# Gathering an expert's token rows as quarter rows and transposing them on VectorE

### Which function is being tuned?

```python
xn = layernorm(x)                                  # x: (8, 2048, 1024) f32, one batch element per core
y  = x + attention(xn) + ffn(xn)
# attention: 8 heads, low-rank q and kv (32), rotary part 32, softmax over 2048 keys
# ffn(xn): a router picks 2 of E = 8 experts per token
g = relu(einsum('btd,edf->btef', xn, wg))          # D = 1024, FF = 2048
p = einsum('btd,edf->btef', xn, wp)
all_out = einsum('btef,efd->bted', g * p, wo)
expert_out = sum(take_along_axis(all_out, topk_idx) * topk_gates)
ffn = xn + expert_out
```

### Which lines change?

For experts 1 to 7 a row is gathered as four quarter rows of 512 bytes. A gather now fills 128 partitions with the four quarters of 32 tokens (quarter a on partitions 32a to 32a+31), so an expert takes 17 gathers instead of 5, one behind each of the column blocks 1 to 13 of the up stage and two behind each of 14 and 15. The indices (four times the row plus the quarter) come from 16 small f32 matmuls and one VectorE operation in the first block of expert 0. VectorE then transposes 32x32 blocks from the gathered tile straight into `xT`, tile 0 ahead of the down stage, the others behind its row tiles 0 to 3. The order of features over partitions in `xT` stays the same. TensorE's transposes and their PSUM slots are gone for these experts; expert 0 keeps the old way. The scratch `rs` of the 32-row tile moves into `qt`, with a wait ahead of the copy that next writes `qt`.

```diff
--- before.py
+++ after.py
@@ -31,7 +31,7 @@
 NW = 12
 
 
-KB, KR, KT, KE, KV, KP, KI, KO, KD, KW = 0, 1, 9, 10, 34, 50, 51, 179, 307, 339
+KB, KR, KT, KE, KV, KP, KI, KO, KD, KA, KW = 0, 1, 9, 10, 34, 50, 51, 179, 307, 339, 340
 KF = KW + 768
 
 BF = ml_dtypes.bfloat16
@@ -94,7 +94,7 @@
 LWFT = 5
 
 JORD = (0, 4, 1, 2, 3)
-XAT = ((0,), (1,), (2, 3), (4,), ())
+XAT = ((1,), (2,), (3,), (4,), ())
 
 GFT = ((1, 2, 3, 4, 5), (10, 11, 12, 13, 14))
 
@@ -194,6 +194,8 @@
                 use(("CB", 0), (0, 1, 2))
             if e == 0 and ft == LWFT:
                 use(("LW", 0), (0, 1, 2))
+            if e == 0 and ft == 0:
+                use(("LQ", 0), (0, 1, 2))
             for i in projected(e, ft):
                 use(("Y", i), (0, 1, 2))
         if by_rows(e):
@@ -204,10 +206,6 @@
                 use(("H", e), (0, 1, 2))
             if q == 2 and next_unit(e) is not None:
                 use(("Q", next_unit(e)), (0, 1, 2))
-            if e + 1 < E:
-
-                for j in XAT[q]:
-                    use(("X", e + 1, j), [k for k in ((0, 1, 2, 3) if q >= 2 else (0, 1, 2)) if k != where[("O", e, q)]])
     return where, before
 
 
@@ -240,7 +238,9 @@
     if k == "RK":
         return "v_t", 20
     if k == "LS":
-        return "v_ls", 3
+        return "v_ls", 4
+    if k == "LQ":
+        return "v_ls", 5
     if k == "LW":
         return "v_wl", 1
     if k == "W":
@@ -324,7 +324,10 @@
 
         yg = [S["yg"][:, j, :] for j in range(4)]
         yg.append(S["moe"][:, 16 * CAP + 5 * D:16 * CAP + 5 * D + 2 * D].bitcast(F32))
-        rs = S["moe"][0:64, 16 * CAP:16 * CAP + 2 * D].bitcast(F32)
+        rs = S["qt"][0:64].rearrange("p a b c -> p (a b c)").bitcast(F32)
+        xsq = S["moe"][:, 16 * CAP:16 * CAP + 17 * 256].rearrange("p (b d) -> p b d", b=17)
+        l4 = S["moe"][:, 16 * CAP + 7 * D:16 * CAP + 7 * D + 320].bitcast(I32)
+        dxq = dxn.rearrange("t (a d) -> (t a) d", a=4)
         WO = S["yg"].rearrange("p a b -> p (a b)").bitcast(BF16).rearrange("p (c d) -> p c d", d=D)
         xin = ring[:, 3:11, :].rearrange("p a b -> p (a b)").bitcast(F32).rearrange("p (s d) -> p s d", s=XSLOTS)
         xbk = [S["xT"][:, :, 0:512], ring[:, 2, :].rearrange("p (c t) -> p c t", c=8)]
@@ -488,11 +491,18 @@
                     g.dma_start(out=dst.rearrange("p (f d) -> p f d", f=4),
                                 in_=src.rearrange("(f p) d -> p f d", p=128)).then_inc(m["w%d" % i], 16)
 
+            def gather_quarters(e, b):
+                if b == 0 and e == 1:
+                    g.wait_ge(m["t_x"], 5)
+                    g.wait_ge(m["v_ls"], 5)
+                if b == 0 and e >= 2:
+                    g.wait_ge(m["v_x"], 5 * e)
+                c = (b % 4) * 40 + 5 * e + b // 4
+                off = bass.IndirectOffsetOnAxis(ap=l4[:, c:c + 1], axis=0)
+                g.indirect_dma_start(out=xsq[:, b, :].bitcast(I32), out_offset=None, in_=dxq, in_offset=off
+                                     ).then_inc(m["xs%d" % (b // 4)], 16)
+
             def gather_x(e, j):
-                if j == 0 and e >= 1:
-                    g.wait_ge(m["t_x"], 5 * e)
-                if j == 0 and e >= 2:
-                    g.wait_ge(m["v_ea"], 5 * (e - 2) + 2)
                 r = 128 if j < 4 else 32
                 off = bass.IndirectOffsetOnAxis(ap=S["lst"][0:r, 5 * e + j:5 * e + j + 1], axis=0)
                 g.indirect_dma_start(out=xsb[0:r, j, :].bitcast(I32), out_offset=None, in_=dxn, in_offset=off
@@ -501,7 +511,7 @@
             def gather_y(e, q):
 
                 if q == 0 and e == 0:
-                    g.wait_ge(m["t_gt"], 8)
+                    g.wait_ge(m["t_gt"], 9)
                 if q == 0 and e >= 1:
                     g.wait_ge(m["sc"], 80 * e)
                 if q == 0 and e in YB:
@@ -565,23 +575,24 @@
             for i in range(4, NW):
                 load_w(0, i)
             for e in range(E):
-                xft, yft = GFT
+                yft = GFT[1]
                 if e == 0:
-                    xft, yft = (1, 2, 3, 4, 5), (6, 7, 8, 9, 10)
+                    yft = (6, 7, 8, 9, 10)
                 if e == WE:
 
                     yft = (11, 12, 13, 14, 15)
                 if e == 6:
-                    xft, yft = GFT[1], GFT[0]
+                    yft = GFT[0]
                 for ft in range(16):
                     if ft == (8 if e else 11) and e < E - 1:
                         for i in range(4):
                             load_w(e + 1, i)
                     if e == WE and ft == 11:
                         g.wait_ge(m["t_wp"], 3)
-                    if ft in xft and e + 1 < E:
+                    if e + 1 < E and ft >= 1:
                         g.wait_ge(m["t_g"], 16 * e + ft)
-                        gather_x(e + 1, xft.index(ft))
+                        for b in ([ft - 1] if ft < 14 else [2 * ft - 15, 2 * ft - 14]):
+                            gather_quarters(e + 1, b)
                     if ft in yft:
                         g.wait_ge(m["t_g"], 16 * e + ft)
                         gather_y(e, yft.index(ft))
@@ -888,6 +899,15 @@
                                           start=(j == 0), stop=(j == 2 * NT - 1))
                         mm.then_inc(m["t_gt"], 1)
 
+            def quarter_lists():
+                k = take(("LQ", 0))
+                t.wait_ge(m["v_ls"], 4)
+                for b in range(4):
+                    for a in range(4):
+                        mm = t.matmul(pb[32 * a:32 * a + 32, k * 1024 + 40 * b:k * 1024 + 40 * b + 40],
+                                      S["eyef"][:, 32 * b:32 * b + 32], S["wl"], start=True, stop=True)
+                mm.then_inc(m["t_gt"], 1)
+
             def weight_lists():
                 k = take(("LW", 0))
                 t.wait_ge(m["v_pc"], 12)
@@ -1048,6 +1068,8 @@
                         out_weights(WFT.index(ft))
                     if e == WE and ft == CFT:
                         bias_everywhere()
+                    if e == 0 and ft == 0:
+                        quarter_lists()
                     if e == 0 and ft == LWFT:
                         weight_lists()
                     for i in projected(e, ft):
@@ -1063,10 +1085,7 @@
                         down(e, q)
                     if q == 2 and next_unit(e) is not None:
                         q_proj(next_unit(e))
-                    if e + 1 < E:
-                        for j in XAT[q]:
-                            x_tile(e + 1, j)
-                    elif q == 0:
+                    if e + 1 == E and q == 0:
                         range_flag()
 
             t.wait_ge(m["v_fl"], 1)
@@ -1393,6 +1412,13 @@
                 v.tensor_scalar(S["lz"], pb[:, o:o + 40], 0.0, float(2 * T), ALU.is_equal, ALU.mult).then_inc(m["v_ls"], 1)
                 v.wait_ge(m["v_ls"], 2)
                 v.scalar_tensor_tensor(S["lsts"], pb[:, o:o + 40], -1.0, S["lz"], ALU.add, ALU.add).then_inc(m["v_ls"], 1)
+                v.tensor_scalar(S["wl"], pb[:, o:o + 40], -1.0, 0.0, ALU.add, ALU.max).then_inc(m["v_ls"], 1)
+
+            def quarter_indices(k):
+                v.wait_ge(m["t_gt"], 8)
+                v.wait_ge(m["xw"], NT * 16)
+                v.tensor_scalar(l4, pb[:, k * 1024:k * 1024 + 160], 4.0, S["cf"][:, KA:KA + 1], ALU.mult, ALU.add
+                                ).then_inc(m["v_ls"], 1)
 
             def weight_pieces():
 
@@ -1422,7 +1448,7 @@
 
             def slot_weights(k):
 
-                v.wait_ge(m["t_gt"], 8)
+                v.wait_ge(m["t_gt"], 9)
                 v.tensor_reduce(S["wl"], pb[:, k * 1024:k * 1024 + 120].rearrange("p (q c) -> p c q", q=3), axis=AX.X,
                                 op=ALU.add).then_inc(m["v_wl"], 1)
                 v.wait_ge(m["v_wl"], 1)
@@ -1430,6 +1456,8 @@
 
             def evac_q(u, k):
                 v.wait_ge(m["t_q"], u + 1)
+                if u >= 2:
+                    v.wait_ge(m["v_ea"], 5 * (u - 2) + 2)
                 v.tensor_copy(S["qt"][:, u % 2, :, :].rearrange("p a b -> p (a b)"), slot(k)).then_inc(m["v_q"], 1)
 
             def copy_unit(u):
@@ -1518,6 +1546,14 @@
                 v.tensor_copy(S["xT"][:, :, j * 128:j * 128 + r], bankb(2 * k).rearrange("p (c t) -> p c t", c=8)[:, :, 0:r]
                               ).then_inc(m["v_x"], 1)
 
+            def turn_rows(e, j):
+                n = 4 if j < 4 else 1
+                if j == 0:
+                    v.wait_ge(m["t_r"], 2 * e)
+                v.wait_ge(m["xs%d" % j], (16 + 64 * e) if j < 4 else 16 * (e + 1))
+                v.transpose(S["xT"][:, :, j * 128:j * 128 + 32 * n].rearrange("p c (b i) -> p b c i", b=n),
+                            xsq[:, 4 * j:4 * j + n, :].rearrange("p b (i c) -> p b c i", c=8)).then_inc(m["v_x"], 1)
+
             def range_sums():
                 v.reduce_max(cs[:, 0, 0:1], S["zst"][:, 0:8], axis=AX.X).then_inc(m["v_zf"], 1)
```

(8 more changed lines are left out.)

### Where does the old version spend its time?

The page is one execution under the profiler, slowest core; times in us unless marked ns, Lnnn a source line. Parts: engine busy times, 40 slices in busy tenths (PEclk is TensorE's granted clock), DMA queues, the critical chain, the costliest instruction groups (busy, mean ns, idle before and its releaser), DMA issues.

```text
span 991.5 us, 20449 instructions; the slowest of 8 cores (979.1 to 991.5 us)
## 1 busy us (share of the span) xinstructions
PE 947.3 (96%) x8003; PEld 428.8 (43%) x8003; DVE 362.2 (37%) x556; ACT 377.0 (38%) x461; POOL 222.4 (22%) x249
## 2 busy tenths in 40 slices
PE   5787999999999999999999999999999999999997
PEld 2532344444444443444434444444344444444443
DVE  5844332361117113352416242162414411163432
ACT  3867555105540454215450345305451265301110
POOL 5713212113221311222112302113112312111101
PEclk8888899999999999999999999999999999999999
DMA  9999999999899799989999799898999798798821
GB/s 260 311 166 296 181 167 233 164 185 170 148 203 167 163 166 186 199 195 191 223 206 160 185 215 214 182 204 180 226 177 182 179 175 165 149 207 177 209 85 69
DMA packets 77109, 186.43 MB, mean 188 GB/s; under 512 B 5551, under 2 KB 5807, under 8 KB 76975
## 3 DMA queue, kind: packets, MB, share of 16 engines
q0 software_dynamic: 65056, 146.58, 81.1%
q1 hardware_dynamic: 11952, 38.45, 11.6%
HBM read 250.31 MB, written 38.80 MB: 292 GB/s over the span
## 4 chain that ended last, share of the span: by engine, by line
PE 89%; DVE 3%; ACT 3%; issue 2%; DMA 2%; another core or an unknown queue 1%; SPq 0%; POOLq 0%; DVEq 0%; ACTq 0%
PE psum L926 44%; PE psum L986 22%; PE psum L800 6%; PE psum L753 5%; PE psum L963 3%; PE psum L904 2%; ACT s_Eb L1720 2%; DMA s_ring<-x 2%; PE psum L810 2%; PE psum L1012 1%; PE psum L704 1%; DVE s_bst L1189 1%; PE psum L999 1%; PE psum L767 0%
## 5 line engine op out<-in xcount | busy, mean ns | idle before, releaser
L926 PE MATMUL psum<-s_xT,s_ring 64*128 64x512 bf16 (+1 forms) x3728 | 474.5, 377 | 6.3 <-remote 4.8
L1720 ACT ACTIVATE s_Eb<-psum 128x1024 bf16<-128x1024 f32 x256 | 247.4, 1024 | 206.7 <-PE psum L754 187.5
L926 PEld LDWEIGHTS psum<-s_xT,s_ring 64*128 64x128 bf16 (+1 forms) x3728 | 199.2, 94 | 256.1 <-issue 56.4
L1563 DVE TENSOR_TENSOR s_moe<-s_rl,psum 128x512 bf16<-128x512 bf16 x128 | 88.0, 688 | 398.2 <-PE psum L926 393.9
L986 PE MATMUL psum<-s_ring,s_moe 128*128 128x512 bf16 x992 | 220.4, 379 | 0.4 <-DVE s_yg L1475 0.3
L1752 ACT ACTIVATE s_rl<-psum 128x512 bf16<-128x512 f32 x128 | 76.5, 597 | 237.8 <-PE psum L926 231.6
L986 PEld LDWEIGHTS psum<-s_ring,s_moe 128*128 128x128 bf16 x992 | 95.3, 98 | 111.7 <-issue 1.3
L753 PE MATMUL psum<-s_qt,s_P 64*128 64x512 bf16 x256 | 81.2, 387 | 6.7 <-ACT s_Eb L1720 4.8
L754 PE MATMUL psum<-s_qt,s_kk 64*128 64x512 bf16 x256 | 81.5, 388 | 0.0
L523 POOL DMA_INDIRECT y<-s_yg,s_lsts x32 | 31.6, 988 | 190.0 <-DVE s_yg L1475 184.7
L478 POOL DMA_DIRECT2D s_ring<-wg x32 | 25.4, 801 | 214.5 <-PE psum L963 120.0
(11 more groups left out here) (200 smaller groups left out, 610.2 us busy)
## 6 DMA issues: line engine op xcount, KB each, us to landing
s_ring<-wg POOLq DMA_DIRECT2D x32, 1024.0 KB
s_ring<-wp POOLq DMA_DIRECT2D x32, 1024.0 KB, 29.3
s_ring<-wexp POOLq DMA_DIRECT2D x32, 1024.0 KB, 33.7
s_ring<-x SPq DMA_DIRECT2D x16, 512.0 KB, 16.7
y<-s_ring SPq DMA_DIRECT2D x16, 512.0 KB, 12.2
s_yg<-y SPq DMA_DIRECT2D x16, 512.0 KB, 14.3
y<-s_yg SPq DMA_DIRECT2D x16, 512.0 KB, 8.1
xn_rows<-s_moe SPq DMA_DIRECT2D x16, 256.0 KB, 10.4
```

The costliest lines, as they stand in the source:

```text
L926: return t.matmul(bank(2 * k + i), wt[:, c % 4, (ft % 8) * 128:(ft % 8 + 1) * 128], S["xT"][r0:r1, c, 0:TC], start=start, stop=stop)
L1563: v.tensor_tensor(hT[:, p, 0:TC], S["rl"][:, n % 2, :], bank(2 * k + 1), ALU.mult).then_inc(m["v_h"], 1)
L1720: s.activation(out=S["Eb"][:, n2 % 4, :], in_=slot(WHERE[("S", n2)]), func=AF.Exp, scale=SC).then_inc(m["s_ex"], 1)
```

### How long did it take before?

| | us |
|---|---|
| time, median of 3 runs | 1004.07 (995.01 to 1005.21) |
| the profiled execution's own time | 993.12 |
| its span, slowest core | 991.5 |
| TensorE busy | 947.3 (96%) |
| VectorE busy | 362.2 (37%) |
| ScalarE busy | 377.0 (38%) |
| GpSimd busy | 222.4 (22%) |
| mean granted TensorE clock, all cores | 0.980 to 0.989 |

### What did the forecast say?

TensorE was taken to bound the kernel: 21 us of transposes leave its path and 3 us of index matmuls and PSUM waits come onto it, so 18 us saved and 986 us, with a range of 974 to 1012 us.

### Faster or slower?

The edit cost 1.2% of the run time.

| | before | after |
|---|---|---|
| time, median of 13 runs each | 997.95 us (993.73 to 1011.61) | 1014.28 us (1004.68 to 1039.94) |
| ratio of after to before | | 1.0122, 95% interval 1.0089 to 1.0155 |
| span, profiled execution, slowest core | 991.5 us (core 1) | 1004.2 us (core 7) |
| TensorE busy, slowest core | 947.3 us | 935.7 us |
| VectorE busy, slowest core | 362.2 us | 400.4 us |

The kernel is 1.2% slower; 986 us was forecast.

A forecast was written before the change was run, and what follows sets the result against it.

The forecast's parts named there:

- the 18 us that were to be saved: Whole kernel: 21 us of TensorE transposes gone, less 3 us for index matmuls and PSUM waits.
- TensorE bounds the kernel and 21 us of transposes leave its path: Down stages: TensorE busy 24.99 of 25.00 us; 0.6 us a tile, five tiles, seven experts, 21 us saved.
- the 3.0 us forecast: TensorE's path, each expert: transposes of five tiles at 0.6 us a tile leave it.
- 2 us for the matmuls that make the indices and 1 us for waits on PSUM slots: Added to TensorE's path: 16 little f32 matmuls, about 2 us; reordered PSUM slots, perhaps 1 us.
- A VectorE transpose of at most 1.3 us per tile: VectorE: transpose replaces a 0.6 us copy per tile; room for it, being busy 17.11 of 25 us at its fullest.
- The forecast of 5 us more VectorE time in an expert: VectorE, each expert: 5 us more even at 1.3 us a tile, against copies of 0.6 us given up.
- off the path: GpSimd: 84 more gathers of 0.97 us, 81 us over seven experts, adding nothing to the kernel's time.
- The strongest way to the other side: DMA queue: 11,424 more packets, 40 to 70 us more engine load, late weights, end near 1018 us; slower over 1%: 0.18.

### Why was the prediction wrong?

**The main cause.** The change raises the gathers of token rows from 5 to 17 per expert, 84 more indirect DMAs issued by GpSimd, and on cores 4 to 7 they hold up TensorE, by stalls of up to 4.14 us inside the up stages, most of all where GpSimd issues several one behind the other. The kernel before with nothing but 84 small gathers of 64 bytes a row added took 1027.3 and 1028.9 us, against 991.7 to 1001.1 us without them, all of it on cores 4 to 7; the changed kernel with only 5 of the 17 gathers issued took 977.4 to 990.2 us. The small gathers took the median of cores 4 to 7 from 989.5 to 1021.0 us, which is 31.5 / 84 = 0.38 us on average for each added issue, an estimate; against some 32 us for 84 of them stand the 18 us that were to be saved. The measured time is that of the slowest core, so a gain on cores 0 to 3 does not show in it.

**TensorE bounds the kernel and 21 us of transposes leave its path: right.** From one expert's down stage to the next a core without stalls took 112.4 us before and 109.5 us with the change and five gathers of the seventeen, 2.9 us less, near the 3.0 us forecast. Over the kernel, cores 0 to 3 came to 962.7 to 964.2 us with five gathers, from 980 to 985 us.

**2 us for the matmuls that make the indices and 1 us for waits on PSUM slots: the first too much, harmless.** The matmuls stand in the trace of core 0 with 0.49 us; no run takes the 1 us apart.

**A VectorE transpose of at most 1.3 us per tile: the size was wrong, the conclusion right.** A full tile takes 2.00 us where the copy took 0.68 us, and VectorE is busy 20.07 of 25 us in a down stage, yet TensorE is busy all 25.00 us there. The forecast of 5 us more VectorE time in an expert is 5 x (1.3 - 0.6) = 3.5 us by its own terms; the traces have 60.8 us of transposes in seven experts against 23.4 us of copies in eight, 5.8 us more in an expert. TensorE waited for a transpose only ahead of expert 1's up stage, 1.57 us on core 1 and 0.96 us on core 3. The Trainium skill, in "Vector Engine (DVE) Microarchitecture Reference", section "3.8 The reshape front-end and per-opcode configuration", has the 32x32 transpose sustain one element per cycle per lane; at the 0.96 GHz of its page "VectorE: DVE Perf Modes", section "Specifications", the 1024 elements would be 1.07 us, an estimate. The trace has nearly twice that for this input, which is read with a stride of 8 elements, and the measurement decides; no run here tells whether the stride is the reason.

**84 more gathers issued by GpSimd, 81 us of its time, were put at no cost, as "off the path": this is the step that failed.** By busy time it holds: GpSimd went from 222.4 to 303.5 us and is idle 70% of the span. But on cores 4 to 7 an issue also costs TensorE time. That it is the indirect DMAs of GpSimd as such, and not its busy time, the bytes or the rows, was shown from three sides. Memsets that keep GpSimd just as busy, in place of gathers added to the kernel before, left it at 988.3 us. As many pieces of 512 bytes, issued as plain DMAs from ScalarE's queue in the changed kernel, gave 977 to 990 us. Added gathers of 16 rows cost as much as those of 128 (1028.4 and 1029.5 us against 1027.3 and 1028.9 us). The same gathers moved in pairs to earlier column blocks kept the loss as a whole (1004.7 and 1011.4 us), though it was smaller in the stretches where they then stood less close together. Not taken apart are the work of issuing and what each indirect DMA leaves in GpSimd's queue (32 packets even with 16 rows), and the number of GpSimd's plain DMAs was never changed. In core 7's trace TensorE and ScalarE stop together in such a train of issues and start again within 0.01 us of each other, both waiting, by the kernel, for semaphores that TensorE raises; that these arrive late is read from the trace and was not tested by itself. What delays them no run here shows, nor why the changed kernel meets it on cores 4 to 7; the profile of the kernel before has four such stalls of 1.4 to 2.0 us on cores 1 and 2 and one on core 7, so the other half is not free of it.

**Part of the loss is the clock.** On core 7, behind a stall of 4.14 us, 16 matmuls took 3.60 us in place of 1.90 us, the pace of 1.2 in place of 2.4 GHz; the granted clock from 744 to 760 us is 0.79. Of the 36.5 us between core 0 (967.7 us) and core 7 (1004.2 us) after the change, 26.3 - 0.8 = 25.5 us are gaps of over 0.35 us; the other 11 us are slowed matmuls, smaller gaps and 2.3 us of the front of the kernel. How much of the slowing the stalls bring about is open: cores 2 and 3, with 0.8 and 1.8 us of such gaps, have a lower mean granted clock (0.965 and 0.967) than core 7 (0.973).

**The strongest way to the other side was 11,424 more DMA packets, engines with more to carry, and weights that come late: it named the right side for a wrong reason.** The packets rose by 1,344, from 65,056 to 66,400, and the queue's share stayed (81.1% and 81.2%). 1,344 is 84 times 16: one packet more per issue and engine, and none for the splitting of rows into quarters. The Trainium skill, "DMA: Bandwidth & Descriptors", section "Why a DMA increments its semaphore by 16 and not by 1", says that all 16 engines post a completion for a DMA issued by GpSimd. The trace agrees, with its 16 packets more per issue.

**The range and the chances.** The range of 974 to 1012 us did not hold the median of 1014.28 us, and slower by over 1% had a chance of 0.18. The 986 us were 18 us off the 1004.07 us of three runs of the kernel before, whose thirteen runs had a median of 997.95 us. A sign was there to be read: the kernel before already has gaps marked "remote" behind four gathers of `y` issued 1.2 us apart, as of 1.99 us on core 1 at 504.7 us and of 1.66 us on core 7 at 615.5 us.

### What carries over to other kernels?

Count the indirect DMAs that GpSimd issues as a possible cost on TensorE and ScalarE, whatever they carry: here one more issue cost cores 4 to 7 some 0.4 us on average, more where issues stood close together, so a layout that needs three times as many gathers has to pay for them, even where the queue and GpSimd have room. With eight cores, price a change for the slowest group and look at all cores first, since a gain on half of them is no gain. A gap marked "remote" in which two engines stop and start together need not be a missing input; look at what the engine that is not waiting does in those microseconds.

### What did the runs show of the hardware that was not expected?

- Trains of indirect DMA issues on GpSimd, one every 1.2 us, hold up TensorE, and ScalarE with it, by up to 4.14 us on cores 4 to 7, and hardly on cores 0 to 3 with the same program. In the profile of the kernel before, cores 1 and 2 show four such stalls, and core 7 one.
- An indirect DMA of 16 rows takes GpSimd 0.851 us, one of 128 rows 0.959 us, and with 84 of either added the kernel takes 1027 to 1030 us.
- Pieces issued by GpSimd share packets: 128 quarter rows of 512 bytes made as many data packets as the 32 whole rows they replace. (84 gathers more made 66,400 - 63,712 = 2,688 packets, 32 each, 16 of them the completions.) The same number of pieces issued from ScalarE's queue made 12,096 packets in 84 DMAs, 144 each, which is one per piece and 16.
- The memset kernel was 0.6% faster than before. Its memsets stand between the issues and so space them out: in the stretches from the down tile of expert 0 to that of expert 6 at most two stand 1.2 us apart, where up to five did before, and none of its gaps of over 0.35 us after 195 us is marked "remote", where five were. That the spacing is the reason was not tested by itself.
